# Choice, ranks and row table of the second half placed ahead of shared activations and down parts; small first loads on other queues

## What was changed

On the loads: the skip factors go to ScalarE's queue, third in it; the column of skip factors that is added to the taps is second in SyncE's queue, where it was fifth. TensorE does 30 transposes of warming where it did 36. On VectorE the gains of the first half are computed inside the loop over the units, and those of the second half behind the first half's slots; the second half's choice stands ahead of the product of tile 2; the row table is copied ahead of the product of tile 4. On TensorE the first half's ranks stand between the parts of tile 2, the second half's ranks ahead of the down part of tile 2, and the second half's slot rows between the parts of tile 4. On ScalarE the copy of the ranks stands ahead of the normalised rows, and the second half's logits ahead of the SiLU of tile 2, behind a one-element SiLU.

```diff
--- before.py
+++ after.py
@@ -35,7 +35,7 @@
     NP = E // 2
     SLOTS, OWN = 7, 4
     RX, RY = 8, 4
-    WARM = 36
+    WARM = 30
     OWN_Q = 3
     CH = -(-FS // P)
     rows_of = lambda i: min(P, FS - i * P)
@@ -201,10 +201,9 @@
         @block.sync
         def _(sp):
             sp.dma_start(x_sb[:, 0:GB], x[:, 0:GB]).then_inc(in_x[0], 16)
-            sp.dma_start(skip_sb[:], skip[:, 0:QH]).then_inc(in_skip, 16)
+            sp.dma_start(taps_skip, skip[0:1].rearrange("o h -> h o")).then_inc(in_taps, 16)
             sp.dma_start(toep[:, 0:2], ker[:, 0:2]).then_inc(in_toep[0], 16)
             sp.dma_start(taps_sb, taps).then_inc(in_taps, 16)
-            sp.dma_start(taps_skip, skip[0:1].rearrange("o h -> h o")).then_inc(in_taps, 16)
             sp.dma_start(toep[:, 2:QH], ker[:, 2:QH]).then_inc(in_toep[1], 16)
             sp.dma_start(ctxT[:, 0, 1:], ctx[0, :, 1:]).then_inc(in_ctx[1], 16)
             sp.dma_start(x_sb[:, QB:B], x[:, QB:B]).then_inc(in_x[2], 16)
@@ -419,6 +418,7 @@
             A = nc.scalar.activation
             act.dma_start(ctxT[:, 0, 0], ctx[0, :, 0]).then_inc(in_ctx[0], 16)
             act.dma_start(x_sb[:, GB:QB], x[:, GB:QB]).then_inc(in_x[1], 16)
+            act.dma_start(skip_sb[:], skip[:, 0:QH]).then_inc(in_skip, 16)
             bc = lambda ap, n: bass.AP(tensor=ap.tensor, offset=ap.offset, ap=[[0, P], [1, n]])
             act.dma_start(gates[:, 0:1], bc(g_xattn, 1)).then_inc(in_gates, 16)
             act.dma_start(gates[:, 1:2], bc(g_ffn, 1)).then_inc(in_gates, 16)
@@ -551,13 +551,14 @@
             sh_silu(1)
             A(primed[:, 1:2], primed[:, 0:1], ACT.Sqrt)
             roots(1)
+            ranks_out()
             rows(1)
-            ranks_out()
             rows_T_out(1, 0)
             rows_T_out(1, 1)
             choice_numbers(0)
+            A(primed[:, 1:2], primed[:, 0:1], ACT.Silu)
+            logits_out(1)
             sh_silu(2)
-            logits_out(1)
             sh_silu(3)
             choice_numbers(1)
             act.wait_ge(log_copied, 2)
@@ -842,12 +843,13 @@
                     if k == 2:
                         out_stats(1)
                         out_ask(0)
+                    if k == 4:
+                        gains(0)
                     if k == 5:
                         stage_lo(0)
             units_sum(PAIRS - 1)
             choose(0)
 
-            gains(0)
             sh_mul(0)
             add_out(2)
             out_stats(2)
@@ -856,14 +858,14 @@
             out_ask(1)
             sh_mul(1)
             norms(1)
+            place(0)
             gains(1)
-            place(0)
+            choose(1)
             sh_mul(2)
-            choose(1)
             place(1)
             sh_mul(3)
+            slot_rows()
             sh_mul(4)
-            slot_rows()
             arguments()
             shared_gate()
             sh_mul(5)
@@ -1071,21 +1073,23 @@
             out_T(2)
             out_T(3)
             sh_gu(1, (1,))
-            sh_gu(2)
+            sh_gu(2, (0,))
             ranks(0)
+            sh_gu(2, (1,))
             sh_dn(0)
             rows_T(2)
             rows_T(3)
             sh_dn(1)
             logits(1)
-            sh_gu(3)
+            sh_gu(3, (0,))
+            sh_gu(3, (1,))
+            ranks(1)
             sh_dn(2)
-            ranks(1)
+            slot_rows(0)
             sh_gu(4, (0,))
-            slot_rows(0)
+            slot_rows(1)
             sh_gu(4, (1,))
             sh_dn(3)
-            slot_rows(1)
             sh_gu(5)
             sh_dn(4)
 
```

## What the kernel has to compute

```python
x = x + tanh(g_xattn[0]) * xattn(ctx, ctx, layernorm(x), ssm_kernel, D, 8)
x = x + tanh(g_ffn[0]) * ffn(layernorm(x), ...)
# xattn: x is (8, 128, 256), 16 heads of 8
kv = einsum('bhil,bhjl->bijhl', k, v)
out = causal_conv(kv, ssm_kernel) + kv * D
out = einsum('bijhl,bhil->bjhl', out, q)
# ffn: 1024 tokens of width 256, E=32, F=176, FS=704, CAP=128
x = w_norm * rmsnorm(inp)
probs = softmax(x @ w_router); w_topk, sel = top_k(probs, 4)
# rank of each (token, choice) inside its expert; ranks of 128 and more are dropped
y = (silu(buf @ w_gate) * (buf @ w_up)) @ w_down        # per expert
out = scatter_add(y * w_topk)
sh = silu(x @ sw_gate) * (x @ sw_up) @ sw_down
out = inp + out + sigmoid(x @ w_shared_gate) * sh
```

## Where the time went without the edit

| | |
|---|---|
| time, median of 3 runs | 202.54 us (201.1 to 202.83) |
| profiled execution, its time and span | 202.22 us, 200.4 us |
| TensorE matmuls busy | 185.4 us (92%) |
| VectorE busy | 113.6 us (57%) |
| GpSimd busy | 130.2 us (65%) |
| ScalarE busy | 78.6 us (39%) |
| chain that ended last | PE 38%, DVE 22%, POOL 15%, DMA 12% |
| mean granted TensorE clock | 0.997 |

### One profiled run, no edit

How to read it: one execution, slowest core, us unless ns; L and a number is a source line. 1 busy time by engine, 2 the same in 40 slices (tenths; PEclk the granted TensorE clock), 3 DMA queues, 4 the chain that set the end, 5 groups by cost and what they waited for, 6 DMA issues and landing times.

```text
span 200.4 us, 3017 instructions
## 1 busy us (share of the span) xinstructions
PE 185.4 (92%) x924; PEld 144.0 (72%) x924; DVE 113.6 (57%) x294; ACT 78.6 (39%) x182; POOL 130.2 (65%) x152
## 2 busy tenths in 40 slices
PE   4997999999979997999999999999899997999993
PEld 4965767668757985777777777767577775888872
DVE  1459998996999968343353333323233333059993
ACT  3422590056236866124644444333244442821110
POOL 5889998999979940577787777777777333300000
PEclk9999999999999999999999999999999999999998
DMA  5779999996000898233899999999633111199902
GB/s 162 267 173 361 399 308 352 387 384 219 11 0 0 253 293 285 66 103 107 236 317 308 314 321 305 303 314 284 196 104 105 52 50 66 54 282 349 312 3 105
DMA packets 22511, 42.64 MB, mean 213 GB/s; under 512 B 3142, under 2 KB 15915, under 8 KB 22496
## 3 DMA queue, kind: packets, MB, share of 16 engines
q1 hardware_dynamic: 18848, 33.97, 51.5%
q0 software_dynamic: 3072, 8.08, 13.0%
q10 hardware_dynamic: 576, 0.39, 0.6%
HBM read 32.24 MB, written 10.51 MB: 213 GB/s over the span
## 4 chain that ended last, share of the span: by engine, by line
PE 38%; DVE 22%; POOL 15%; DMA 12%; issue 9%; ACT 2%; POOLq 0%; DVEq 0%; SPq 0%; ACTq 0%
PE banks L1112 11%; PE banks L1133 9%; DMA y_scratch<-toep,row_to 8%; DVE x_sb L889 5%; PE banks L1045 4%; POOL toep L367 4%; DVE oT L651 3%; PE banks L913 3%; POOL kv L277 3%; POOL y_scratch L372 3%; DVE prod L643 3%; POOL prod L331 2%; DMA kv<-y_scratch 2%; PE banks L1100 2%; PE banks L941 2%
## 5 line engine op out<-in xcount | busy, mean ns | idle before, releaser
L372 POOL DMA_INDIRECT y_scratch<-toep,row_to x32 | 33.1, 1035 | 17.6 <-ACT toep L522 9.1
L367 POOL DMA_INDIRECT toep<-z_scratch,row_of x32 | 31.4, 982 | 17.3 <-DVE row_of L735 7.9
L795 DVE TENSOR_TENSOR act_u<-act_g,banks 128x176 f32<-128x176 f32 x32 | 10.8, 338 | 42.4 <-ACT act_g L516 42.4
L941 PE MATMUL banks<-kv,toep 128*128 128x384 f32 x64 | 26.5, 496 | 2.4 <-DVE prod L643 2.0
L1112 PE MATMUL banks<-wgu,xeT 128*128 128x352 f32 x80 | 27.0, 460 | 0.0
L277 POOL TENSOR_TENSOR kv<-ctxT 128x512 f32<-128x512 f32 x24 | 24.2, 1042 | 2.3 <-DMA ctxT<-in_ctx 2.3
L1045 PE MATMUL banks<-sdn,sa 128*128 128x256 f32 (+1 forms) x96 | 23.1, 382 | 1.4 <-DVE sa L780 1.1
L1133 PE MATMUL banks<-wdn,toep 88*128 88x256 f32 x80 | 21.0, 384 | 2.4 <-ACT toep L522 1.3
L522 ACT ACTIVATE toep<-banks 128x256 f32<-128x256 f32 x32 | 12.3, 385 | 26.9 <-PE banks L1133 16.3
L801 DVE COPY toep<-banks 88x256 f32<-88x256 f32 x32 | 13.5, 420 | 14.0 <-PE banks L1124 14.0
L1045 PEld LDWEIGHTS banks<-sdn,sa 128*128 128x128 f32 (+1 forms) x96 | 17.8, 189 | 4.8 <-DVE sa L780 1.5
(11 more groups left out here) (134 smaller groups left out, 334.5 us busy)
## 6 DMA issues: line engine op xcount, KB each, us to landing
wgu<-in_w_gate_up SPq DMA_DIRECT2D x10, 704.0 KB
kv<-in_w_gate_up SPq DMA_DIRECT2D x6, 704.0 KB
y_scratch<-xnT SPq DMA_DIRECT2D x1, 4096.0 KB, 24.2
kv<-y_scratch SPq DMA_DIRECT2D x8, 512.0 KB, 7.3
wdn<-in_L_ffn_w_down SPq DMA_DIRECT2D x10, 352.0 KB
kv<-in_L_ffn_w_down SPq DMA_DIRECT2D x6, 352.0 KB
toep<-t_scratch SPq DMA_DIRECT2D x3, 512.0 KB, 5.6
wgu<-in_sw_gate_up SPq DMA_DIRECT2D x2, 704.0 KB, 7.3
```

Source lines behind the costliest of these rows:

```text
L367: nc.gpsimd.indirect_dma_start(xe[:, e % RX], None, z_dram, bass.IndirectOffsetOnAxis(ap=row_of[:, e:e + 1], axis=0)).then_inc(in_xe[e % R ...
L372: nc.gpsimd.indirect_dma_start(y_dram, bass.IndirectOffsetOnAxis(ap=row_to[:, e:e + 1], axis=0), ye[:, e % RY], None, bounds_check=TOPK * ...
L941: T.matmul(o, toep[:, h, 0:P], pairs, start=True, stop=False)
```

## Expected

The prediction took TensorE to bound the stretch from the shared matmuls through the experts, and VectorE the start. 1.5 + 0.2 - 0.3 + 0.5, about 1.9 us off 202.54 us, gave 200.6 us, range 198.9 to 202.3 us.

## Measured

Slower: a run takes 1.0% more time than it did.

The kernel after the change takes 203.54 us (median of 12 runs), the kernel before 201.34 us in runs on the same chip: a ratio of 1.0102, with a 95% interval of 1.0074 to 1.013. So it is 1.0% slower. A ratio is taken over fast executions alone, without those more than 1.5% above the fastest of the same kernel, while a median is over all of them, so the two can differ by a few tenths of a per cent. The profiled execution took 203.68 us, with a span of 201.9 us; TensorE's mean granted clock in it was 0.976, where the kernel before had 0.997.

The account below looks back on a forecast made before the run.

Parts of the forecast that it names:

- the gather then lands before the sixth shared tile is through: Before the experts: table written about 4 us earlier, near 77.5 us, so TensorE's 0.4 us wait for first gathered rows goes.
- The strongest way to the other side: Gains cost 0.9 us, TensorE waits 1.5 us behind the choice, gathers await stored rows: 203.2 us; slower by over 1%: 0.06.
- the sum: All terms of the forecast: 1.5 + 0.2 - 0.3 + 0.5, about 1.9 us off 202.54 us.
- The waits in TensorE's shared work: TensorE before the experts: 1.1 us before a down part and 0.4 us for rows go; rank copy gives another 0.2 us.
- waiting behind the second half's choice: TensorE's shared work: a down part may wait for VectorE's product behind the second half's choice, a loss of 0.3 us.
- The start: Beginning of the kernel: fewer transposes and an earlier taps scalar carry 0.7 us, 0.5 us net after the moved gains.
- The gains moved into VectorE's loop: First half's gains ahead of the choice on VectorE: estimated 0.9 us, though VectorE may find room for them.

Follow-up runs that it names:

- the start alone: Kernel before, with only 30 warming transposes in place of 36 and the two small skip-factor loads on their new places: 201.50 us, ratio 1.0009.
- the new order alone: Kernel after the change, with 36 warming transposes and the two small loads back where they were: 203.13 us, ratio 1.0074.

## Looking back

### Why the prediction was wrong

The forecast was 200.6 us, 1.9 us under the 202.54 us of the first three runs of the kernel before; measured were 203.54 us against 201.34 us, 1.0% more. Points in time below are read from one traced execution of each kernel.

- **The main cause.** The new order wrote the table of rows 4.1 us earlier (77.17 against 81.23 us), but GpSimd's first gather of rows stayed where it was (81.67 against 81.71 us). It also needs the second half's rows stored in memory. That store stands behind 2.1 MB of expert weights in SyncE's queue; issued at 71.4 us in both kernels, it landed at 78.6 us before and at 80.9 us after. Meanwhile TensorE's shared work ended 1.0 us earlier (83.4 against 84.4 us; 0.5 us of that was there at the first shared matmul). So its wait for the first rows grew from 0.45 to 1.66 us, and behind it TensorE's granted clock went from 2.4 to 1.2 GHz for most of 86 to 94 us. The clock cost about 3.2 us: the fourth expert was 3.5 us late, less 0.24 us by which the stage began late.
- **What shows it.** With the second store put ahead of the weights, the gather started at 78.12 us, right behind the table; but beside the weights' traffic it took 7.0 us to land, TensorE waited 1.88 us, and the kernel took 204.70 us. With two pairs' weights sent ahead of both stores, the gathers landed within 3.0 us, TensorE didn't wait for them, the clock stayed at 1.00, and the same order took 198.79 us, a ratio of 0.9857. With the idle time filled with transposes that compute nothing, it took 202.28 us in place of 203.54 us, at a clock of 1.00 in the trace. The first two show where the rows were held, the third that the idle time brings the clock down.
- **The step that failed: "the gather then lands before the sixth shared tile is through".** It took the wait that the profile names, the table, for the only one, and put the store at nothing. The profile has the store's landing, and it wasn't looked up. In the kernel before it lay at 78.6 us, hidden 2.6 us ahead of the table, so moving the table by 4 us could bring the gather forward by less than that; in the kernel after it lay 3.7 us behind the table, and the first rows landed at 85.0 us, 1.6 us after TensorE's shared work had ended. The strongest way to the other side had this wait in it, with 203.2 us, a figure whose terms are not added up there; but slower by over 1% was given a chance of 0.06.
- **The new order also moved the store, by 2.3 us.** The first half's slot tables came earlier on VectorE (62.56 to 65.84 us) and now ran beside GpSimd's first four products of the rows with the norm weights, which took 4.75 us from 62.35 us on, where they had taken 2.79 us. The first store waits for them and went out 1.9 us later, and so did all weights behind it. An estimate from these traces: with the store landing at 78.6 us as before, the gather would start 0.8 us behind it (as 81.67 us is behind 80.9 us) and land 3.4 us later, at 82.8 us, ahead of TensorE's 83.4 us. So this side effect may have made the whole wait; no run here took it away alone. As to its cause: GpSimd has two groups of four such products, one for each half. The group beside slot tables took 4.78 us before (the second) and 4.75 us after (the first), the other group 2.79 and 3.27 us. The section "Who interferes with whom" of the page "SBUF — State Buffer" in the Trainium skill says that VectorE and GpSimd exclude one another on a shared pair of ports; the two traces agree with that.
- **The clock was not in the sum at all.** A wait of 1.2 us more was worth at most 1.2 us in it. It moved the start of the expert stage by only 0.24 us, and the clock then cost 3.2 us. The section "HAM oscillation — how this bites in real kernels" of the page "TensorE: Matmul & The Clock Gate" in the Trainium skill describes a kernel whose TensorE waits for a transfer and starts its next tile at the low clock. This trace agrees in part: four matmuls took 2.56 us instead of 1.35 us behind the wait, but the work did not start low: TensorE went on at 85.08 us, the granted clock was still 1.00 up to 86.5 us, and 0.53 in the half microsecond after it.
- **The waits in TensorE's shared work: right in kind, and paid for.** The wait of 1.1 us for VectorE's product in front of a down part is gone, and the 0.2 us of waiting for the copy of the ranks too. Against them 0.3 us had been put for waiting behind the second half's choice. That term was too small: the ranks, standing ahead of the down part, waited 1.1 us.
- **The start: expected 0.5 us net, nothing measured.** With the start alone the kernel took 201.50 us against 201.28 us, ratio 1.0009. Six transposes less had been counted as 1.1 us; from the 6.67 us before, the transposes came down to 6.01 us in the kernel after and to 5.24 us with the start alone. The taps' scalar came 0.75 us earlier (6.82 against 7.57 us), but the skip factors reached ScalarE later (6.62 against 4.71 us), and in the trace of the start alone 0.14 us were left at the down part that waits for VectorE. The gains moved into VectorE's loop cost nothing, as had been allowed for: VectorE was not full there but had an idle stretch of 2.06 us in front of 46.73 us, where they now stand.
- **Not foreseen, and on the good side.** In the kernel before ScalarE waited 10.7 us in all for scattered rows between 86 and 150 us; after, 1.1 us, and with the weights sent first 1.4 us. From the fourth expert's gate and up parts to the last down part it is 76.9 us before and 74.8 us after, so 2.1 us of the 3.5 us came back. The traced execution of the kernel before was a long one, at 202.22 us. The same way took 76.0 us with the start alone and 75.8 us with the weights sent ahead in the old order. Against these only about 1 us comes back, which leaves some 2.4 us, near the 2.2 us between the medians.

What stays open: why one execution of the same program keeps its clock while another loses it. With the new order alone the time went from 201.52 to 204.69 us, and the runs of 204.04, 204.32 and 204.41 us had a mean clock of 0.982; the one traced waited 0.91 us and kept its clock.

### What to carry to other kernels

A wait for several things shows only the last. Before moving that one earlier, look up when each of the others is ready, transfers in a queue above all, and whether the same change moves them too. Here the new order alone cost 0.7% and the earlier weights alone changed nothing, but both together gained 1.4%. Where TensorE's stream is being packed, a new gap of 1 to 2 us in it has to be priced with the clock that may go with it, not only with its length, and weights that aren't needed yet should not stand ahead of a small store that is.

### What was not expected of the hardware

- Behind 1.66 us of waiting (and behind 1.88 us, with the second store put first) TensorE's granted clock fell to 1.2 GHz, not at once but from about 86.5 us on; after a wait of 1.2 us near 58 us, 1.1 us near 71 us and 0.91 us in front of the first expert (in the trace of the new order alone) the clock stayed at 1.00. Four gate and up matmuls took 1.35 us at the upper level and 2.56 us at the lower.
- A store of 512 KB behind 2.1 MB of weights in SyncE's queue took 7.2 and 9.5 us to landing; ahead of them it took 3.6 us, and with them sent earlier 3.7 us (4.3 us in the old order).
- Indirect gathers on GpSimd's queue slow down beside the weights on SyncE's queue: 7.0 us to landing (median) in the run with the second store put first (291 GB/s at that time), 2.7 us with the weights sent ahead.
